# Gate affine two pairs ahead, logits padded to 128 columns; ranks over tiles by triangular matmuls; second expert bias moved to the combine

### What is the reference?

```python
x = x + gnn(_layernorm(x), edge_index, ...)            # ends in a batch norm: z * scale + offset
xn = _layernorm(x)
gate_logits = xn @ gate_w + gate_b                     # 16 experts
topk_vals, topk_idx = jax.lax.top_k(gate_logits, 2)
topk_w = jax.nn.softmax(topk_vals, axis=-1)
h = relu(einsum('bsh,ehf->bsef', xn, w1) + b1)         # F = 512
expert_out = einsum('bsef,efh->bseh', h, w2) + b2
moe = sum(topk_w * expert_out[topk_idx])
y = xn + moe
x = x + layernorm(y) * gamma + beta
```

### Which lines change?

In the gate, ScalarE's batch-norm step and TensorE's turn-back run two pairs ahead instead of one, with rings of four and three buffers; the order of work on ScalarE, TensorE and VectorE is changed to match, z and x are loaded separately, and the gate weights are padded with zeros from 16 to 128 columns. In the route, TensorE counts the one-hots of every tile in seven chunks, and two groups of matmuls with a constant 0/1 matrix add the counts of earlier tiles to the ranks in PSUM; the scan on VectorE goes. GpSimd builds that matrix in place of the one that picked bias rows, and also makes a table of each token's 16 expert weights, which lies in the place of the logits. The second bias's split into three bfloat16 parts, its trip through DRAM and its matmul per expert tile go; the combine adds (weights x bias) to the sums by matmuls in PSUM, and VectorE and ScalarE read them there. The token rows shrink from 272 to 258 values, and the fourth part of the second weights is loaded after the second gather has landed.

```diff
-RW = D + 16
+RW = D + 2
+GW = 128
 # gate: SyncE
+                    if b + 4 < NB:
+                        load_z(b + 4)
                     if b + RING < NB:
-                        load(b + RING)
+                        load_x(b + RING)
 # gate: ScalarE
                     if b >= 2:
                         copy(b - 2)
+                    if b + 2 < NB:
+                        normalize(b + 2)
                     if 1 <= b <= NB:
                         spread(b - 1)
-                    if b + 1 < NB:
-                        normalize(b + 1)
 # gate: TensorE (the gate matmuls now stand before the second turn)
-                    if b + 1 < NB:
-                        back(b + 1)
+                    if b + 2 < NB:
+                        back(b + 2)
...
-                                last = pe.matmul(gps[a % 2][:, t * NE:(t + 1) * NE], xnT[a % 2][:, t, c * P:(c + 1) * P], gw[:, c, :],
+                                last = pe.matmul(gps[a % 2][:, t * GW:(t + 1) * GW], xnT[a % 2][:, t, c * P:(c + 1) * P], gw[:, c, :],
 # gate: VectorE, order in one step before and after
-   x1(b), rstd(b-1), stats(b), shift(b-1), xn(b-1), mv(b), logits(b-3)
+   rstd(b-1), x1(b), shift(b-1), xn(b-1), stats(b), logits(b-3), mv(b)
 # route: VectorE
-                dve.wait_ge(s_b, 16)
-                step(dve.tensor_copy(bpart[:, 0, :], brow[:]))
...
-                while d < NT:
-                    step(dve.tensor_copy(run[b][:, 0:d, :], run[a][:, 0:d, :]))
-                    step(dve.tensor_tensor(run[b][:, d:NT, :], run[a][:, d:NT, :], run[a][:, 0:NT - d, :], ALU.add))
-                    a, b, d = b, a, 2 * d
...
+                dve.wait_ge(s_mm, 1)
+                for c, first, end_t in ((0, 0, SPLIT), (1, SPLIT, NT)):
+                    step.later(dve.tensor_tensor(place[:, first:end_t, :], pre[:, c, ...], start[:]..., ALU.add))
 # route: TensorE (CT = 7 tiles in a chunk; ScalarE copies the counts to bfloat16)
+                for j in range(NT // CT):
+                    last = pe.matmul(chunk_ps[0:CT * NE, j // 4, ...], flat[:, j * CT * NE:(j + 1) * CT * NE], all_ones[:], ...)
+                last.then_inc(s_chunk, 1)
+                pe.matmul(pre[:, 0, 0:CUT], below[:], flat[:, 0:CUT], start=True, stop=False)
+                pe.matmul(pre[:, 1, 0:TE - CUT], below[:], flat[:, CUT:TE], start=True, stop=False)
+                pe.wait_ge(s_chunk_in, 2)
+                pe.wait_ge(s_earlier, 1)
+                for j in range(NT // CT):
+                    last = pe.matmul(tot[:], chunk[:, j, :], earlier[:, CT, :], ...)
+                last.then_inc(s_total, 1)
+                # and eleven matmuls chunk[:, j, :] x earlier[...] into pre, then s_mm
 # experts
+                sp.wait_ge(s_in[1], 16)
                 sp.dma_start(m.ew2[3][:], ew2[:, 3 * P:4 * P, :].rearrange("e p f -> p e f")).then_inc(s_w2, 16)
...
-                        pe.matmul(yps[a % 2][:, 0:D], m.pick[:, bass.ds(e, 1), :]..., m.eb2[:], start=True, stop=False)
 # combine: TensorE
+                for b in range(NB):
+                    pe.wait_ge(s_wc, b + 1)
+                    pe.wait_ge(s_in[b % RING], 16 * (b // RING + 1))
+                    wait(pe, s_norm, b - 3)
+                    for t in range(tiles_of(b)):
+                        pe.matmul(y_ps[b % 4][:, t, :], wT[b % 2][:, t, :], b2[:], start=True, stop=False)
+                        last = pe.matmul(y_ps[b % 4][:, t, :], m.ident[:], y[b % RING][:, t, :], start=False, stop=True)
+                    last.then_inc(s_y, 1)
+                    if b + 2 < NB:
+                        turn(b + 2)        # transposes the weights of two tiles; ScalarE copies them to wT
 # combine: VectorE
-                            last = dve.bn_stats(st[b % 2][:, t, :], y[b % RING][:, t, :])
+                            last = dve.bn_stats(st[b % 2][:, t, :], y_ps[b % 4][:, t, :])
```

More of the change, by code:

```diff
@@ L1287, in _, with load_z, load_x @@
             def _(sp):
[L1288 to L1291, removed]
+                def load_z(b):
+                    wait(sp, s_zn, b - 3)
+                    sp.dma_start(zt[b % 4][:, 0:tiles_of(b)].rearrange("p t c n -> p t (c n)"), row_tiles(z_rows, b)).then_inc(s_zt[b % 4], 16)
+                def load_x(b):
+                    r = b % RING
                     wait(sp, s_x1, b - RING + 1)
@@ L1297, in load @@
                         sp.dma_start(xin[r][:], row_tiles(x, b)).then_inc(s_x[r], 16)
-                load(0)
-                sp.dma_start(gw[:], gate_w.rearrange("(k p) n -> p k n", p=P)).then_inc(s_w, 16)
+                load_z(0)
+                load_z(1)
+                load_x(0)
+                load_z(2)
+                load_x(1)
+                sp.dma_start(bet[:], beta.rearrange("(a n) -> a n", a=1).to_broadcast([P, D])).then_inc(s_bet, 16)
+                sp.wait_ge(s_pad, 1)
+                sp.dma_start(gw[:, :, 0:NE], gate_w.rearrange("(k p) n -> p k n", p=P)).then_inc(s_w, 16)
                 sp.dma_start(gb[:], gate_b.rearrange("(a n) -> a n", a=1).to_broadcast([P, NE])).then_inc(s_w, 16)
-                sp.dma_start(bet[:], beta.rearrange("(a n) -> a n", a=1).to_broadcast([P, D])).then_inc(s_bet, 16)
-                load(1)
-                load(2)
+                load_z(3)
+                load_x(2)
                 for b in range(NB):
+                    if b + 4 < NB:
+                        load_z(b + 4)
                     if b + RING < NB:
-                        load(b + RING)
+                        load_x(b + RING)
                     sp.wait_ge(s_xn, b + 1)
@@ L1325, in normalize @@
                 def normalize(b):
-                    r, n = b % RING, tiles_of(b)
-                    act.wait_ge(s_zt[r], 16 * (b // RING + 1))
-                    wait(act, s_zb, b - 1)
+                    n = tiles_of(b)
+                    act.wait_ge(s_zt[b % 4], 16 * (b // 4 + 1))
+                    wait(act, s_zb, b - RING + 1)
                     for c in range(2):
-                        last = act.activation(zn[b % 2][:, 0:n, c, :], zt[r][:, 0:n, c, :], ACT.Identity, bias=m.offset[:, c:c + 1],
+                        last = act.activation(zn[b % RING][:, 0:n, c, :], zt[b % 4][:, 0:n, c, :], ACT.Identity, bias=m.offset[:, c:c + 1],
                                               scale=m.scale[:, c:c + 1])
@@ L1349, in _ @@
                 normalize(0)
+                normalize(1)
                 for k in range(2):
@@ L1370, in back @@
                         for c in range(2):
-                            last = pe.transpose(zps[b % 2][:, t * D + c * P:t * D + (c + 1) * P], zn[b % 2][:, t, c, :], m.ident[:])
+                            last = pe.transpose(zps[b % 2][:, t * D + c * P:t * D + (c + 1) * P], zn[b % RING][:, t, c, :], m.ident[:])
                     last.then_inc(s_zb, 1)
                 back(0)
+                back(1)
                 pe.wait_ge(s_w, 32)
                 for b in range(NB + 2):
-                    if b + 1 < NB:
-                        back(b + 1)
+                    if b + 2 < NB:
+                        back(b + 2)
+                    if b >= 2:
+                        a = b - 2
+                        pe.wait_ge(s_xc, a + 1)
+                        wait(pe, s_lg, a - 1)
+                        for t in range(tiles_of(a)):
+                            for c in range(2):
+                                last = pe.matmul(gps[a % 2][:, t * GW:(t + 1) * GW], xnT[a % 2][:, t, c * P:(c + 1) * P], gw[:, c, :],
+                                                 start=(c == 0), stop=(c == 1))
+                        last.then_inc(s_g, 1)
                     if 1 <= b <= NB:
@@ L1408, in _ @@
                         dve.memset(xin[r][96:P, 0, :], 0.0).then_inc(s_zero, 1)
+                    if 0 <= a < NB:
+                        dve.wait_ge(s_root, a + 1)
+                        wait(dve, s_xn, a - 1)
+                        wait(dve, s_xna, second(a - 1))
+                        dve.reciprocal(rstd[a % 2][:], root[a % 2][:]).then_inc(s_rstd, 1)
                     if b < NB:
@@ L1417, in _ @@
                     if 0 <= a < NB:
[L1418 to L1428, removed]
                         dve.wait_ge(s_rstd, a + 1)
@@ L1436, in _ @@
                     if b < NB:
+                        dve.wait_ge(s_x1, b + 1)
+                        wait(dve, s_mv, b - 1)
+                        for t in range(n):
+                            last = dve.bn_stats(st[q][:, t, :], x1[r][:, t, :])
+                        last.then_inc(s_st, 1)
+                    a = b - 3
+                    if 0 <= a < NB:
+                        n3 = tiles_of(a)
+                        dve.wait_ge(s_g, a + 1)
+                        dve.tensor_tensor(m.logits[:, 2 * a:2 * a + n3, :], gps[a % 2][:, 0:n3 * GW].rearrange("p (t e) -> p t e", t=n3)[:, :, 0:NE],
+                                          gb[:].unsqueeze(1).to_broadcast([P, n3, NE]), ALU.add).then_inc(s_lg, 1)
```

(100 more changed lines are left out.)

69 lines of the change are left out of this document (26 added, 43 removed).

### What did one profiled run look like?

How to read it: one execution, slowest core, us unless ns; L and a number is a source line. 1 busy time by engine, 2 the same in 40 slices (tenths; PEclk the granted TensorE clock), 3 DMA queues, 4 the chain that set the end, 5 groups by cost and what they waited for, 6 DMA issues and landing times. The chain is left out here.

```text
span 2497.1 us, 39203 instructions
## 1 busy us (share of the span) xinstructions
PE 2098.5 (84%) x11458; PEld 1574.1 (63%) x11458; DVE 1277.6 (51%) x3225; ACT 1045.0 (42%) x1694; POOL 412.4 (17%) x357
## 2 busy tenths in 40 slices
PE   0267999999999998789999999946537999999970
PEld 0145777777777776468888888836434666665640
DVE  3978677777777775632222222225583333333327
ACT  0245777777777775533232323224321222221215
POOL 1500000000000000000000000012304555555545
PEclk9998999999999999999999999965568999999995
DMA  1221111111111111332222222155453333333336
GB/s 47 52 71 40 61 60 60 60 60 60 62 64 63 63 60 63 99 105 75 90 75 89 75 88 77 64 189 185 149 141 79 61 57 61 58 57 59 60 49 202
DMA packets 129114, 199.24 MB, mean 80 GB/s; under 512 B 21061, under 2 KB 107428, under 8 KB 129020
## 3 DMA queue, kind: packets, MB, share of 16 engines
q1 hardware_dynamic: 101260, 154.30, 18.7%
q0 software_dynamic: 23504, 34.61, 8.7%
q10 hardware_dynamic: 4256, 9.21, 1.0%
HBM read 116.69 MB, written 87.81 MB: 82 GB/s over the span
## 5 line engine op out<-in xcount | busy, mean ns | idle before, releaser
L745 PE MATMUL sum_ps_b<-h,counts 128*128 128x512 f32 x2401 | 652.7, 408 | 0.0
L1231 PE MATMUL sum_ps_p<-h,wide 128*128 128x512 f32 x2401 | 559.2, 393 | 8.8 <-DVE wide L1165 8.8
L1231 PEld LDWEIGHTS sum_ps_p<-h,wide 128*128 128x128 f32 x2401 | 448.4, 188 | 101.6 <-DVE wide L1165 9.2
L745 PEld LDWEIGHTS sum_ps_b<-h,counts 128*128 128x128 f32 x2401 | 423.4, 189 | 71.8
L768 ACT ACTIVATE counts<-group_ps 128x784 fp32r<-128x784 f32 x392 | 323.8, 826 | 201.7 <-PE group_ps L736 201.7
L1320 POOL TENSOR_TENSOR x_plus_beta<-x,beta_sb 128x512 f32<-128x512 f32 (+1 forms) x25 | 31.6, 1262 | 1528.9 <-DMA beta_sb<-in_L_ffn_beta 1432.6
L698 DVE TENSOR_TENSOR lo_onehot<-iota,loT 128x1024 bf16<-128x1024 f16 x392 | 268.9, 686 | 0.0
L736 PEld LDWEIGHTS group_ps<-key_onehot,lo_onehot 128*128 128x128 bf16 x3136 | 176.7, 116 | 101.5 <-issue 84.1
L736 PE MATMUL group_ps<-key_onehot,lo_onehot 128*128 128x98 bf16 x3136 | 227.3, 215 | 6.0 <-DVE lo_onehot L698 6.0
L1788 PE MATMUL ye_ps<-ew,hidT 128*128 x912 | 227.3, 392 | 0.0
L1775 PE MATMUL hid_ps<-ew,xeT 128*128 x456 | 218.7, 602 | 2.6 <-ACT xeT L1798 1.4
(11 more groups left out here) (255 smaller groups left out, 2131.0 us busy)
## 6 DMA issues: line engine op xcount, KB each, us to landing
counts<-count_bytes SPq DMA_DIRECT2D x49, 784.0 KB, 3.3
bytes_in<-counts SPq DMA_DIRECT2D x49, 784.0 KB, 4.4
ew<-in_L_ffn_w ACTq DMA_DIRECT2D x2, 4096.0 KB, 28.6
ew<-in_L_ffn_w SPq DMA_DIRECT2D x4, 2048.0 KB, 15.6
z_t<-zt_b SPq DMA_DIRECT2D x49, 128.0 KB, 1.7
zt_in<-z_t SPq DMA_DIRECT2D x49, 128.0 KB, 2.1
z_t<-zt_p SPq DMA_DIRECT2D x49, 128.0 KB, 1.7
moe_sums<-token_rows SPq DMA_DIRECT2D x1, 6272.0 KB, 24.6
```

The source lines that it names most:

```text
L745: last = pe.matmul(s.sum_ps[1 - r][:], counts[1 - r][:, h, :], m.h[:, h, :, :].rearrange("p a d -> p (a d)"), start=(h == 0), stop=(h == N ...
L1231: last = pe.matmul(s.sum_ps[r][:], counts[r][:, h, :], m.h[:, h, :, :].rearrange("p a d -> p (a d)"), start=(h == 0), stop=(h == NT - 1))
```

### How long did it take before?

| what | value |
|---|---|
| time before, median of 3 runs | 2498.4 us (2496.24 to 2499.03) |
| the profiled execution's own time, and its span | 2498.86 us, 2497.1 us |
| gate stage, from its first load to its last logits | 1651.7 to 1793.0 us |
| route stage | 1794.2 to 1875.9 us |
| expert stage, from its first load to its last scatter's issue | 1877.0 to 2428.6 us |
| combine stage | 2432.1 to 2497.1 us |
| busy share of the span: TensorE, VectorE, ScalarE, GpSimd | 84%, 51%, 42%, 17% |

### Did it help?

The kernel now needs 1.8% more time.

| | median us | lowest to highest | ratio to before, 95% interval |
|---|---|---|---|
| kernel before | 2498.6 (4 runs) | 2496.24 to 2499.03 | |
| kernel after | 2542.18 (4 runs) | 2541.41 to 2543.25 | 1.0176 [1.0161, 1.0191] |

The account below looks back on a forecast made before the run. The prediction took the gate to be bound by a serial loop per pair and the experts by scatters in series. Gate, route, experts and combine summed as 2498.4 - 22 - 10 - 4 + 5 = 2467 us, range 2449 to 2484.

Parts of the forecast that it names:

- The combine's term: Combine: TensorE adds the bias, 8 passes a pair at 0.25 us, 2.0 us, close to the pair's present time; 5 us charged.
- The danger: Combine: TensorE stays at half clock, 4 us a pair or 50 us more, gate gains only 10: about 2524 us; slower 0.07.
- The gate, 22 us: Gate: preparing two pairs ahead gives 3.5 us a pair; about 17 pairs gain 1.4 us each, 24 us rounded to 22.
- The route, 10 us: Route: scan and four of five wide steps go to TensorE, which still waits for the bias load; 10 us off 14.4.
- The experts, 4 us: Experts: the held-back weight load lets the first gather land some 4 us earlier; 4 us gained.
- the bias matmuls' 31.8 us: Experts: TensorE loses 31.8 us of bias matmuls, but scatters in series set the pace, so this pays about nothing.

### Why was the prediction wrong?

The forecast was 2467 us, 31 us faster; the kernel came out 44 us slower. **The main cause is the combine, from 65.0 to 135.7 us.** The second bias now runs there as a matmul with 16 rows, alternating with a 128-row identity matmul, and in that mix TensorE stayed at a granted clock of 0.50 from the first pair to the last, busy 20.00 of 20.00 us. With the combine and the bias put back as before, and the rest of the change kept, the kernel took 2465.2 us, 77 us less. With nothing but zeros added, to make the 16 rows 128, the clock rose to 1.00 and it took 2493.3 us, 49 us less.

The Trainium skill, in TensorE: Matmul & The Clock Gate, section Part 1: The HAM clock gate (the "warmup" mystery), says that "the default state is throttled, and activity releases the throttle". A run with eight dense matmuls put ahead of the combine's loop agrees in part: they brought the clock to 1.00. The combine doesn't agree, if activity is read as the busy rows of a profile: 20.00 of 20.00 us at 0.50, and in that run a fall from 1.00 to 0.50 in the second pair with no idle time on TensorE (the kernel took 2546.7 us). The measurement decides.

Point by point:

- **The combine's term, eight passes at 0.25 us or 2.0 us a pair and 5 us in all, is the step that failed.** The 0.25 us came from the expert stage, where TensorE runs at full clock with 128 rows. In the combine a pass took 0.575 us and eight took 4.6 us of a pair of 5.03 us; +70.7 us in place of +5. Two things lie in the 0.575 us. The clock is one: with the bias padded to 128 rows a pass took 0.425 us at 0.50 and 0.22 us at 1.00. The mix is the other: at 0.50 it took 0.575 instead of 0.425 us, at 1.00 (in the pair behind the dense matmuls) 0.31 instead of 0.22 us. The row that gave a warning was there before: the granted clock of 0.50 in the combine's window. The forecast read it as the clock of an idle engine that would warm up in a few pairs.
- **The danger was named and priced too low.** The way to end slower was TensorE at half clock through the combine, at 4 us a pair or 50 us more, and slower got a chance of 0.07. That is what happened, at 5.03 us a pair and 70.7 us more, because the price took half clock to double a pass of 0.25 us and no more, and left out the turn of the weights, 0.43 us a pair. The gate did not keep the low clock, as that case also assumed.
- **A second cost was missed: the loads.** SyncE issues the load of a pair right behind the store of the result five pairs earlier, and the new combine has a step more, on TensorE, between a load and its store. With the bias padded to 128 rows, the clock at 1.00 and four buffers a pair still took about 2.8 us, TensorE standing up to 1.9 us between two pairs, and the combine 85.3 us; with eight buffers 73.9 us, and the kernel 2478.7 us. In the kernel as changed this doesn't show, since TensorE is never idle there.
- **The gate, 22 us: the size is right by luck (21.7 us, 20.2 of them in the gate itself), the reason is not.** The forecast was 3.5 us a pair from the new order, set by VectorE's 2.6 us of work and a root, with TensorE at the low clock beside it at 3.6 us. In fact TensorE and ScalarE form the loop that remains, at 3.65 us a pair, and it is that short because the clock is at 1.00. With the gate weights left at 16 columns the clock stayed at 0.50, a pair took 5.24 us against 4.89 before, and the kernel took 2566.1 us, 24 us more. TensorE was busy 3.5 us of those 5.24 (13.40 of 20.00 us), near the forecast's figure; the waits for ScalarE between its steps were left out. So the new order alone lost time, and the padding carries the gain. What the padding gives in the old order was not run.
- **The route, 10 us, came to 3.2.** The forecast moved the wide steps of the ranks from VectorE to TensorE and left out what else would then stand in the way. The steps left VectorE, but the stretch ahead of the ranks' use only shrank from 17.0 to 13.1 us. GpSimd's table of weights, new for the combine, ran at the same time, and three small steps of VectorE beside it took 1.53, 1.45 and 1.69 us; with the combine and the bias put back as before, and so without the table, they took 0.20, 0.17 and 0.17 us, and the stretch 8.8 us. The route then took 76.2 us, 7.2 less than before, still short of the 10 forecast; VectorE still waited 2.17 us there for the exponential, which ScalarE now takes behind the new counts (3.34 us in the changed kernel). Its start waits for the bias load in every version, as the forecast said.
- **The experts, 4 us, came to 1.3.** The held-back weight load did what was forecast: TensorE had the first rows 3.0 us after the first gather, 6.9 before, and the first scatter came 4.4 us sooner (18.2 us after the first gather, 22.6 before). But the chain of 113 steps behind it took 529.7 us instead of 526.8; why is not shown. That the bias matmuls' 31.8 us pay nothing there held: with them back the experts took 551.0 us, without them 553.1.

What stays open: why the clock tells the two mixes apart; whether 16-row matmuls without 128-row ones between them hold it down too, which was not run; and the 3.6 us that the loop of the padded combine with eight buffers still takes more than the old one (the other 5.8 us of the difference, 73.9 against 64.5 us, lie ahead of its first store).

### What carries over to other kernels?

Price a new matmul on an idle TensorE at the clock that the stage has, not at the one where the sample pass was measured, and look for the case in which it is busy and still not granted the full clock: a factor of two on a stage's new bottleneck outweighs work saved on engines that were waiting anyway. A few rows or columns of zeros can be the cheaper form of a small matmul (here 49 us for 16 to 128 rows, and in the gate's new order 24 us for 16 to 128 columns). And where loads are issued behind stores, a step added between the two eats up the lead that the load buffers gave.

### What did the runs show of the hardware?

- A TensorE that is never idle can stay at 1.2 GHz for over 120 us (2409 to 2531 us in the combine after the change), and can fall back to it from 2.4 GHz while busy (the run with dense matmuls ahead of the combine): with 16-row matmuls alternating with 128-row ones it did both, with 128-row matmuls alone it rose to 2.4 GHz in the second pair.
- In the gate TensorE stayed at 1.2 GHz with 16 columns of gate weights (busy 13.40 of 20.00 us) and, from about 1700 us on, ran at 2.4 GHz with 128 (busy 10.35 of 20.00 us), with the order of work the same.
- Alternating matmuls of 16 and 128 rows also cost at a given clock: 0.575 against 0.425 us a pass of 256 columns at 1.2 GHz, 0.31 against 0.22 us at 2.4 GHz.
- A 128x16 cast on VectorE took 1.45 and 1.69 us beside a 128x784 GpSimd tensor operation, and 0.17 us without one; a 128x49 subtraction took 1.53 us, and 0.20 us without. Each ended within 0.1 us of the end of the GpSimd operation. The Trainium skill, GPSIMD Engine Reference, section 8. Key points, says that GpSimd shares its SBUF interfaces with VectorE, and names contention with VectorE instructions in a 2-port mode or with two SBUF inputs. The subtraction, which has two inputs, agrees, by 1.3 us; for the casts, which have one and lost 1.3 and 1.5 us, no run here shows the mode.
